# Deformable gather: the additions over nine taps written for VectorE instead of GpSimd

## The edit

GpSimd's `fold` is gone. In `group`, VectorE adds each later triple of taps to the first one as soon as it has weighed it (two additions of 432 elements), and then adds the three taps left (two of 144). Every addition waits for the result of the instruction before it. The waits of the weighings for GpSimd's fold are gone too, and the tile's reduction waits for VectorE's own count. The sum over nine taps is taken in another order.

```diff
--- before.py
+++ after.py
@@ -787,27 +787,6 @@
             pool.memset(hs[:, 0:1, :], 0.0).then_inc(s_zero, 1)
             pool.memset(hc[:, :], 0.0).then_inc(s_zero, 1)
             pool.iota(own_int[:, :], pattern=[[TILE, CHUNKS]], base=0, channel_multiplier=1).then_inc(s_zero, 1)
-            pool.sem_inc(s_fold, 2)
-
-            def fold(q, k, g):
-
-                n = G * q + g
-                by = prod[g % 2]
-                pool.wait_ge(s_product, START + AHEAD + TRIPLES * (n + 1))
-                pool.tensor_tensor(by[:, 0:4, :], by[:, 0:4, :], by[:, 4:8, :], ALU.add).then_inc(s_add, 1)
-                pool.wait_ge(s_add, START + 3 * n + 1)
-                pool.tensor_tensor(by[:, 0:2, :], by[:, 0:2, :], by[:, 2:4, :], ALU.add).then_inc(s_add, 1)
-                pool.wait_ge(s_add, START + 3 * n + 2)
-                pool.tensor_tensor(by[:, 0, :], by[:, 0, :], by[:, 1, :], ALU.add).then_inc(s_add, 1)
-                if g == 0:
-                    pool.wait_ge(s_sum, START + q + 1)
-                pool.wait_ge(s_add, START + 3 * n + 3)
-                pool.tensor_tensor(folded[k][:, g, :], by[:, 0, :], by[:, 8, :], ALU.add).then_inc(s_fold, 1)
-
-            with pool.Fori(0, S.TILES // 2) as p:
-                for k in range(2):
-                    for g in range(G):
-                        fold(2 * p + k, k, g)
 
         @block.tensor
         def _(pe):
@@ -929,14 +908,15 @@
 
                 n = G * q + g
                 dve.wait_ge(s_gathered, START + AHEAD + TRIPLES * n + m + 1)
-                if m == 0:
-                    dve.wait_ge(s_fold, START + n + 1)
                 at = (g * TAPS + m * PER_BANK) * WIN
                 w = weight[k][:, at:at + PER_BANK * WIN].rearrange("p (s c) -> p s c", c=1).broadcast_to([TILE, PER_BANK * WIN, GC])
                 dve.tensor_tensor(prod[g % 2][:, m * PER_BANK:(m + 1) * PER_BANK, :].rearrange("p t (w c) -> p (t w) c", c=GC),
                                   bank(g % 2, m)[:, 0:PER_BANK * UNIT].rearrange("p (s c) -> p s c", c=GC), w, ALU.mult).then_inc(s_product, 1)
 
             def group(q, j, p, k, g, steps, before):
+                n = G * q + g
+                by = prod[g % 2]
+                triple = lambda m: by[:, m * PER_BANK:(m + 1) * PER_BANK, :]
                 steps(0)
                 one_hot((g + 1) % G, (g + 1) % 2, (G // RING) * q + (g + 1) // RING)
                 if g == 0:
@@ -945,12 +925,20 @@
                 steps(1)
                 for m in range(1, TRIPLES):
                     weigh(q, k, g, m)
+                    dve.wait_ge(s_product, START + AHEAD + TRIPLES * n + m + 1)
+                    if m > 1:
+                        dve.wait_ge(s_add, START + 3 * n + m - 1)
+                    dve.tensor_tensor(triple(0), triple(0), triple(m), ALU.add).then_inc(s_add, 1)
+                dve.wait_ge(s_add, START + 3 * n + 2)
+                dve.tensor_tensor(by[:, 0, :], by[:, 0, :], by[:, 1, :], ALU.add).then_inc(s_add, 1)
+                dve.wait_ge(s_add, START + 3 * n + 3)
+                dve.tensor_tensor(folded[k][:, g, :], by[:, 0, :], by[:, 2, :], ALU.add).then_inc(s_fold, 1)
                 if before is not None:
                     before(g)
 
             def tail(q, j, b, k, n):
                 if n == 2:
-                    dve.wait_ge(s_fold, START + 2 + G * (q + 1))
+                    dve.wait_ge(s_fold, START + G * (q + 1))
                     dve.tensor_reduce(summed[k][:, :].rearrange("p (g c) -> p g c", g=G), folded[k][:, :, :].rearrange("p g (w c) -> p g c w", c=GC),
                                       AX.X, ALU.add).then_inc(s_sum, 1)
                 if n == 5:
```

## The computation

```python
samp = _bilinear_gather(xg, pxf, pyf, Hp, Wp).reshape(B, G, H, W, K2, GC)   # G = 8, K2 = 9, GC = 16
out = jnp.sum(samp * maskg[..., None], axis=4)                              # the sum over nine taps
out = out.transpose(0, 2, 3, 1, 4).reshape(B, H, W, C)
return out @ w_out + b_out
...
def step(carry, xs):                     # 1024 steps, one after the other, over x of shape (8, 1024, 128)
    ...
    c_new = h * c + i_t * g_t
    h_new = o_t * jnp.tanh(c_new)
```

## Where the time went without the edit

| what | before |
| --- | --- |
| median of three runs | 7147.41 us (7132.81 to 7153.06) |
| the profiled execution, its span | 7160.69 us, 7158.8 us |
| busy over the span: TensorE, VectorE, ScalarE, GpSimd | 71%, 62%, 22%, 37% |
| stretch 2000 to 4000 us: TensorE, VectorE, GpSimd busy | 1567.5, 1521.5, 851.7 us |
| granted clock in 2000 to 3000 and 3000 to 4000 us | 0.93, 0.94 of full |
| two one-hot instructions of a group (L925) with GpSimd working, and without | 1.42 us, 0.95 us |
| three weighings (L936) in a row in the first pass | 1.62 us |
| first pass, from the weighings at 984.46 us to those at 1017.33 us | 32.87 us for 8 groups |
| recurrence passes, from one L797 to the next: plain group, group with L954 | 6.66 us, 7.44 us |

### One profiled run, no edit

The page is one execution under the profiler, slowest core; times in us unless marked ns, Lnnn a source line. Parts: engine busy times, 40 slices in busy tenths (PEclk is TensorE's granted clock), DMA queues, the critical chain, the costliest instruction groups (busy, mean ns, idle before and its releaser), DMA issues. The chain is left out here.

```text
span 7158.8 us, 136336 instructions
## 1 busy us (share of the span) xinstructions
PE 5099.0 (71%) x44814; PEld 4275.4 (60%) x44825; DVE 4447.1 (62%) x10252; ACT 1587.1 (22%) x4354; POOL 2623.2 (37%) x2903
## 2 busy tenths in 40 slices
PE   4666687878778777777787787677773355968396
PEld 2333587767767767777677677564332225833296
DVE  3444596768777767778687777325659953622232
ACT  2333101111111111111111111113332232313273
POOL 2333583434434434434344344000013306420544
PEclk7555798989998989999899999557986677979698
DMA  1111342212222222222122122000000033302132
GB/s 43 51 51 55 108 145 73 77 58 89 78 62 77 78 70 79 78 73 78 62 88 77 60 88 68 0 0 0 3 2 0 0 98 92 99 24 80 52 97 74
DMA packets 290228, 445.30 MB, mean 62 GB/s; under 512 B 41364, under 2 KB 186902, under 8 KB 281494
## 3 DMA queue, kind: packets, MB, share of 16 engines
q1 hardware_dynamic: 273302, 404.25, 17.6%
q0 software_dynamic: 16384, 33.59, 1.6%
HBM read 340.35 MB, written 97.39 MB: 61 GB/s over the span
## 5 line engine op out<-in xcount | busy, mean ns | idle before, releaser
L838 PE MATMUL bank<-dg_table,dg_one_hot 128*128 128x144 bf16 x27648 | 1986.6, 232 | 87.3 <-DVE dg_one_hot L925 51.1
L838 PEld LDWEIGHTS bank<-dg_table,dg_one_hot 128*128 128x128 bf16 x27648 | 1903.2, 104 | 97.5 <-issue 92.5
L797 POOL TENSOR_TENSOR dg_products<-dg_products 128x576 f32<-128x576 f32 x512 | 731.1, 1428 | 1904.3 <-DVE dg_products L936 1904.3
L820 PE MATMUL bank<-dg_hidden,dg_v_w 128*128 (+1 forms) x6144 | 960.6, 277 | 590.4 <-DVE dg_hidden L917 587.4
L820 PEld LDWEIGHTS bank<-dg_hidden,dg_v_w 128*128 128x128 f32 x6144 | 876.3, 215 | 684.3 <-issue 551.8
L936 DVE TENSOR_TENSOR dg_products<-bank,dg_weight 128x432 f32<-128x432 f32 x1536 | 876.5, 599 | 59.2 <-PE bank L838 54.1
L925 DVE TENSOR_SCALAR dg_one_hot<-dg_index,dg_own_cell 128x1152 bf16<-128x1152 bf16 x1026 | 696.7, 719 | 8.2 <-DMA dg_index<-cell_index 8.2
L877 ACT ACTIVATE dg_gates<-bank 128x24 f32<-128x24 f32 x1024 | 195.8, 191 | 1733.8 <-PE bank L820 1733.8
L913 DVE SCALAR_TENSOR_TENSOR dg_cell<-dg_ig,dg_hc 128x8 f32<-128x8 f32 x1024 | 554.0, 541 | 31.1 <-issue 8.5
L909 DVE SCALAR_TENSOR_TENSOR dg_ig<-dg_gates 128x8 f32<-128x8 f32 x1024 | 260.7, 255 | 465.8 <-ACT dg_gates L877 465.5
L917 DVE TENSOR_TENSOR dg_hidden<-dg_og,dg_tanh_cell 128x8 f32 (+1 forms) x1024 | 247.6, 242 | 448.3 <-ACT dg_tanh_cell L879 448.3
(11 more groups left out here) (393 smaller groups left out, 7395.1 us busy)
## 6 DMA issues: line engine op xcount, KB each, us to landing
dg_index<-cell_index SPq DMA_DIRECT2D x513, 288.0 KB, 3.3
dg_table<-window_table SPq DMA_DIRECT2D x64, 1728.0 KB, 7.6
tap_weight<-df_weight SPq DMA_DIRECT2D x16, 1296.0 KB, 4.8
dg_weight<-tap_weight SPq DMA_DIRECT2D x64, 324.0 KB, 7.9
window_table<-df_windows SPq DMA_DIRECT2D x16, 864.0 KB, 3.5
ex_slot_inputs<-ex_slots_in SPq DMA_DIRECT2D x40, 256.0 KB, 3.3
ex_slots_in<-ex_slot_inputs SPq DMA_DIRECT2D x40, 256.0 KB
ex_slot_outputs<-ex_slots_out SPq DMA_DIRECT2D x40, 256.0 KB
```

The costliest lines, as they stand in the source:

```text
L797: pool.tensor_tensor(by[:, 0:4, :], by[:, 0:4, :], by[:, 4:8, :], ALU.add).then_inc(s_add, 1)
L820: mm = pe.matmul(out[:, g * IMG:(g + 1) * IMG], wv[:, g, :], hs[:, bass.ds(at, 1), :].rearrange("c o w -> c (o w)"), start=False, stop=(g ...
L838: mm = pe.matmul(bank(g % 2, m)[:, at * UNIT:(at + 1) * UNIT], hot[g % 2][c][:, tap * TILE:(tap + 1) * TILE], table[k][:, c, g, e, :], sta ...
```

## Measured

The edit cost 3.0% of the run time.

The kernel after takes 7358.69 us (median of 8 runs, 7337.09 to 7369.05) against 7145.31 us before (8 runs, 7132.81 to 7153.06): a ratio of 1.0297, with a 95% interval of 1.0284 to 1.0311. That is 213 us slower. The two profiled executions have spans of 7158.8 and 7354.4 us, 195.6 us apart; the one of the kernel before was 15 us longer than its median.

A forecast was written before the change was run, and what follows sets the result against it. VectorE and the step chain through it were taken to set the pace in the recurrence passes. 7147 us plus 90 us there and 35 us in the first pass gave about 7272 us, range 7170 to 7370 us.

The forecast's parts named there:

- the mechanism: Recurrence passes: VectorE sets the pace; the change removes a loss of VectorE and adds work to it; chance of slower 0.78.
- GpSimd's additions: Plain group: on VectorE's path though nothing waits for them; without them 1.8 us less at L913, one-hots and L917.
- VectorE's additions: Plain group: 0.61 us for 432 elements, 0.31 us for 144, two of each; with waits 1.9 us added.
- waits that no longer overlap: Plain group: some 0.05 us beside VectorE's four additions, within the 1.9 us added.
- The tile's reduction: L954, once per tile: loses the cover of GpSimd's additions and costs its full length, 1.2 us more per tile.
- The first pass: 8 groups go from 32.9 us to VectorE's sum of 37.5 us; over 8 tiles about 35 us more.
- The lowered clock: Recurrence passes: TensorE is the limit in a tenth of the time, which is taken off the added time.
- The way to the other side: Step chain gains more than counted: a group falls by 0.3 us, kernel near 7050 us; chance of faster 0.14.

## Review

### Why the prediction was right, and where its sizes were off

The prediction was 7272 us, in a range of 7170 to 7370 us: 90 us more in the recurrence passes and 35 us more in the first pass. The measured 7358.69 us lies inside, near the range's upper end. The direction and the mechanism were right, and the rise was undersized: 127 us forecast against the median of 7145 us, 213 us measured.

**The main cause** is that VectorE sets the pace of the gather, so its own additions cost more time than GpSimd's had cost it before. With no addition on either engine the kernel took 6512 us: so VectorE's four additions cost 847 us, and GpSimd's, on an engine of its own, had cost 632 us. The change trades the one for the other. In a plain group, one of a recurrence pass that holds neither the tile's reduction nor its projection, it put 2.0 us of VectorE's time in (1.10 to 3.10 us from the second weighing to the next instruction behind the gather), took 1.8 us of holding away, and the group went from 6.66 to 6.85 us.

**GpSimd's additions were not free, though almost nothing waited for them.** The prediction says that nothing did; in fact the tile's reduction waited 0.44 us a tile for the last one, 28.2 us in all. That they took 1.8 us a group from VectorE was forecast, and holds. With the additions made by VectorE and by GpSimd too, on unrelated data that nothing waits for, the kernel took 8252 us, 894 us more than with VectorE's alone; over 512 groups that is 1.75 us each. (The 632 us above are only 1.23 us a group, because with no additions at all TensorE, busy for 91% of a stretch, comes near its own limit.) A VectorE addition of 144 elements went from 0.31 to 1.39 us beside GpSimd's first one. After the change the 8-element instruction of the recurrence takes 167 ns where it had taken 1.27 us under a GpSimd addition.

**VectorE's additions** were priced at 0.61 and 0.31 us from f32 additions elsewhere in the kernel; they take 608 and 308 ns, 1.83 us for the four. What was undersized is the space around them, which the prediction put at 0.05 us "for waits that no longer overlap". It is 0.17 us: the four additions lengthened VectorE's chain by 2.00 us. So a plain group is 0.19 us longer and not 0.05 to 0.1 us. Most of that miss is one wait: the second large addition begins 0.72 us after the weighing that it waits for, where the first one begins after 0.64 us, because it has two waits in front. With one of the waits taken out the group was 6.77 us, at the upper end of the forecast, and the kernel took 7335 us in place of 7359 us. This term is the main one that was mis-sized: with all eight kinds of group at their medians a tile became 2.8 us longer, where 1.8 us were forecast.

**The tile's reduction** was forecast at 1.2 us more per tile, since it loses the cover of GpSimd's additions. Its group went from 7.43 to 8.89 us, 1.46 us, of which 0.19 us is the longer plain group: 1.27 us. This term was right.

**The first pass** was forecast 35 us longer and is 46.6 us longer (251.9 to 298.5 us for 63 groups). Most of that miss is the stretch of 32.87 us for 8 groups from which the time before was read: eight groups take 31.3 us by their medians at full clock. Two groups of the stretch were long, 4.23 and 4.70 us against 3.69 us, at a granted clock of 1.00; TensorE stood idle for 2.61 us in them, and the profile names no releaser. The step that failed is taking one stretch as typical.

**The lowered clock** was given a discount: a tenth of the time would not get longer, because TensorE is the limit there. No such discount shows: with each group at the median that its kind has at full clock, the groups of the recurrence passes took 154 us more, and what the low clock added to that hardly changed. The mean granted clock fell from 0.93 to 0.88, which the prediction did not see. The time at the lower level (1.2 in place of 2.4 GHz) rose from 436 to 779 us. The fall follows TensorE's longer waits for VectorE: it waits 3.39 us behind a reduction, and of the groups right behind one 52 of 56 are touched by the lower clock, 12 before. But the groups touched were together 147.6 us longer than their kinds' medians, and 151.6 us before: the low clock takes some 150 us in both kernels, and the additional time at it cost nothing, presumably because TensorE would have waited for VectorE in it anyway. Padding TensorE with idle matmuls raised the clock to 0.90 to 0.91, left a plain group at 6.85 us and made the kernel 60 us slower. So the clock is an effect of the slower pace here, and hardly a cause of the 213 us. Two things stay open. What a clock held at 0.93 with no other work added would give was not tried. And of ten runs of the kernel after, those with a lower mean clock tended to be the longer ones (7369.05 us at 0.813, 7337.09 us at 0.820), which no trace here explains.

**The way to the other side**, a recurrence step that gains more than counted from its short instructions, did not come about, because behind it the additions stand in VectorE's own order: the next step's first instruction starts right behind the last addition, its gates long ready.

### What to carry to other kernels

An engine that hardly anything waits for can still be on the path, by holding up the engine that sets the pace: look for small instructions that take many times their own length, and count the stretch that they lose. Moving the work to the pace-setting engine pays only if it adds less there than the other engine took from it; in a plain group here it was 1.8 us taken away against 2.0 us put in. Count the gaps of a chain of dependent instructions too (0.17 us for four), and read a base from several stretches. Ask also what else ran under the cover of the work that is moved: a reduction that had cost 0.8 us costs its full 2.1 us afterwards.

### What the runs showed of the hardware that was not expected

- The hold goes both ways. GpSimd's first addition takes 1.41 us when it starts beside an instruction that does not stop it, and 1.82 us when it starts 0.05 us into a VectorE addition of 0.61 us.
- Not every VectorE instruction is held alike: beside GpSimd's additions a VectorE addition of 144 elements took 1.39 us in place of 0.31 us, the weighing, with one input in a bank, 594 ns and 600 ns without them. The reduction, an f32 instruction with one SBUF input, took 2.12 us beside them and 2.08 us alone.
- A second wait in front of a VectorE instruction, on a semaphore that had been reached 0.6 us before, costs 0.08 to 0.09 us: 0.72 us instead of 0.63 us from the start of a 0.60 us weighing to that of the addition behind it.
- More time at the lower clock level need not cost anything: 668 us in place of 297 us of it in 441 groups, 217 touched in place of 66, and their excess was 4 us smaller.
- The folding reduction of 1152 elements with a stride takes 2.08 us, 1.8 ns for an element with its fixed part, where an f32 addition takes 1.04 ns for one more element (758 ns for 576, 458 ns for 288).
